# A gated cross-attention block: first loads asked for alone, and the statistics of group 1 moved behind the low parts of A

## What was changed

SyncE asks for group 0 and Wk, ScalarE for Wq and the columns; then SyncE waits until both halves of Wq and Wk are in, and asks for the rest, with the mask and the rows now in its own queue. ScalarE loads the table for the exponential with a small Tanh of its own before the first high part, and takes the gates' Tanh behind the first two high parts. On VectorE `statistics(1)` and `mean_var(1)` stand behind the low parts of A and of the latents and the first copy of T.

```diff
@@ block.sync
             for n in range(2):
                 pairs = slice(NC // 2 * n, NC // 2 * (n + 1))
                 sp.dma_start(w_qk[:, 1, pairs, :], wkT[:, pairs, :]).then_inc(wqk_in[n], 16)
+            for n in range(2):
+                sp.wait_ge(wqk_in[n], 32)
+            sp.dma_start(mask_u8[:, :, :].rearrange("p b f -> p (b f)"),
+                         mask.partition_broadcast(P)).then_inc(mask_in, 16)
             sp.dma_start(raw[:, GB:2 * GB, :], kv_in[:, GB:2 * GB, :]).then_inc(raw_in[1], 16)
             for i, w in enumerate((wvT, wo)):
                 sp.dma_start(w_vo[:, i, :, :], w).then_inc(wvo_in, 16)
+            sp.dma_start(row[:, :, :], rows).then_inc(rows_in, 16)
             sp.dma_start(raw[:, 2 * GB:NB, :], kv_in[:, 2 * GB:NB, :]).then_inc(raw_in[2], 16)
             sp.dma_start(x1[:, :, :], x_in).then_inc(x_in_done, 16)
@@ block.scalar
+            def load_exp_table():
+
+                act.wait_ge(half_done, 1)
+                act.activation(gelu_table[:, :], minus_half[:, 0:1], ACT.Tanh)
+
...
             act.dma_start(col[:, :], cols).then_inc(cols_in, 16)
-            act.dma_start(row[:, :, :], rows).then_inc(rows_in, 16)
-            act.dma_start(mask_u8[:, :, :].rearrange("p b f -> p (b f)"),
-                          mask.partition_broadcast(P)).then_inc(mask_in, 16)
+            load_exp_table()
+            a_hi_part(0)
+            a_hi_part(1)
             act.wait_ge(cols_in, 16)
             act.activation(tanh_g[:, :], col[:, G_XATTN:G_FFN + 1], ACT.Tanh).then_inc(gates_done, 1)
-            a_hi_part(0)
-            a_hi_part(1)
             kv_transposed(0)
             a_hi_part(2)
             a_hi_part(3)
@@ block.vector
             standardise(0)
-            statistics(1)
-            mean_var(1)
             a_lo_part(0)
             a_lo_part(1)
             lat_lo(0)
             a_lo_part(2)
             a_lo_part(3)
             t_first(1)
+            statistics(1)
+            mean_var(1)
             variance(1)
             t_first(3)
             standardise(1)
```

## What the kernel has to compute

```python
x = x + tanh(g_xattn) * xattn(ctx, mask, layernorm(x), gm, bm, gl, bl, Wq, Wk, Wv, Wo)
x = x + tanh(g_ffn) * ffn(layernorm(x), U1, V1, b1, U2, V2, b2)

def xattn(features, masks, latents, ...):      # per batch: 64 features, 64 latents, 128 wide, 16 heads of 64
    kv_input = concat([layernorm(features) * gm + bm, lat], axis=1)      # lat = layernorm(latents) * gl + bl
    q, k, v = lat @ Wq, kv_input @ Wk, kv_input @ Wv
    return softmax(q * SCALE @ k.T, masked) @ v @ Wo

def ffn(x, U1, V1, b1, U2, V2, b2):
    return gelu(x @ U1 @ V1 + b1) @ U2 @ V2 + b2
```

## Baseline

| what | before |
|---|---|
| time, median of 3 runs (lowest to highest) | 160.42 us (159.11 to 160.91) |
| span of the profiled execution, slowest core (core 2) | 158.7 us |
| spans of the eight cores | 154.5 to 158.7 us |
| TensorE matmul busy | 143.3 us (90%) |
| ScalarE, VectorE, GpSimd busy | 115.7 us (73%), 110.7 us (70%), 68.7 us (43%) |
| moved by DMA | 5.09 MB |
| matmul busy, core 2, 28 to 40 us and 40 to 60 us | 12.00 of 12 us, 18.86 of 20 us |

### One profiled run, no edit

One profiled execution on the slowest core, in us unless ns is written; L12 is line 12 of the kernel. 1 busy time (PEld: TensorE's weight loads), 2 busy tenths in 40 slices (PEclk: granted clock), 3 DMA queues, 4 the chain that ended last, 5 costly groups with the idle time before them and its releaser, 6 DMA issues.

```text
span 158.7 us, 3049 instructions; the slowest of 8 cores (154.5 to 158.7 us)
## 1 busy us (share of the span) xinstructions
PE 143.3 (90%) x1060; PEld 128.5 (81%) x1060; DVE 110.7 (70%) x280; ACT 115.7 (73%) x400; POOL 68.7 (43%) x76
## 2 busy tenths in 40 slices
PE   6466299999999799999999999999999998999882
PEld 2164399899988799999999999999988997899441
DVE  1140929678899689989486858798789867445842
ACT  0308032899999999998899989796798996664650
POOL 1020239247633628664252726339844757011400
PEclk9999759999999999999999999999999999999998
DMA  4997930000000000000000000000000000000012
GB/s 89 237 124 169 366 120 4 0 4 0 4 0 0 0 0 4 0 2 0 4 0 0 4 0 2 2 2 4 0 0 0 4 0 0 0 4 0 0 66 66
DMA packets 3150, 5.09 MB, mean 32 GB/s; under 512 B 608, under 2 KB 1760, under 8 KB 3136
## 3 DMA queue, kind: packets, MB, share of 16 engines
q1 hardware_dynamic: 2416, 4.05, 9.3%
q10 hardware_dynamic: 720, 0.86, 2.6%
HBM read 4.38 MB, written 0.52 MB: 31 GB/s over the span
## 4 chain that ended last, share of the span: by engine, by line
PE 75%; DMA 9%; ACT 6%; DVE 5%; issue 2%; SPq 1%; DVEq 0%; ACTq 0%
PE bank L363 16%; PE bank L306 14%; PE bank L307 13%; PE bank L308 12%; DMA raw<-kv_in 9%; PE bank L400 7%; PE bank L438 5%; ACT probs L679 4%; PE bank L313 3%; PE bank L481 1%; PE bank L508 1%; PE bank L494 1%; DVE pt_lo L899 1%; ACT w_qk L722 1%; DVE a_lo L862 1%
## 5 line engine op out<-in xcount | busy, mean ns | idle before, releaser
L1147 POOL TENSOR_TENSOR probs<-probs,rsum 128x512 f32<-128x512 f32 x32 | 33.2, 1042 | 48.3 <-DVE rsum L894 48.1
L679 ACT ACTIVATE probs<-bank,neg_max 128x128 f32<-128x128 f32 x128 | 45.9, 393 | 3.3 <-DVE neg_max L887 3.3
L363 PE MATMUL bank<-kvT,tT 128*128 128x128 f32 x256 | 33.4, 276 | 0.0
L363 PEld LDWEIGHTS bank<-kvT,tT 128*128 128x128 f32 x256 | 31.6, 191 | 1.2
L679 ACT ACTIVATION_READ_ACCUMULATOR probs<-bank,neg_max 128x1 f32 x128 | 29.8, 233 | 0.0
L662 ACT ACTIVATE tT<-bank 128x512 f32<-128x512 f32 x28 | 17.3, 619 | 13.6 <-PE bank L308 13.3
L306 PE MATMUL bank<-latT_hi,a_hi 128*128 128x256 f32 x64 | 21.5, 336 | 5.2 <-DVE latT_lo L857 5.2
L899 DVE TENSOR_TENSOR pt_lo<-bank,pt_hi 128x512 fp32r<-128x512 f32 x32 | 21.5, 677 | 1.7 <-ACT pt_hi L685 1.6
L887 DVE TENSOR_REDUCE neg_max<-bank 128x4 f32<-128x512 f32 x32 | 22.0, 689 | 0.8
L685 ACT ACTIVATE pt_hi<-bank 128x512 fp32r<-128x512 f32 x32 | 20.0, 642 | 0.2 <-PE bank L400 0.2
L882 DVE TENSOR_TENSOR bank<-bank,mask_add 128x256 f32<-128x256 f32 x32 | 13.6, 424 | 8.5 <-PE bank L363 8.4
(11 more groups left out here) (100 smaller groups left out, 279.8 us busy)
## 6 DMA issues: line engine op xcount, KB each, us to landing
w_qk<-wqT ACTq DMA_DIRECT2D x2, 256.0 KB, 6.1
raw<-kv_in SPq DMA_DIRECT2D x2, 256.0 KB, 10.0
w_qk<-wkT SPq DMA_DIRECT2D x2, 256.0 KB, 8.5
w_vo<-wvT SPq DMA_DIRECT2D x1, 512.0 KB, 13.7
w_vo<-wo SPq DMA_DIRECT2D x1, 512.0 KB, 14.9
raw<-kv_in SPq DMA_DIRECT2D x1, 512.0 KB, 15.6
x<-x_in SPq DMA_DIRECT2D x1, 512.0 KB, 16.2
out<-raw SPq DMA_DIRECT2D x3, 128.0 KB, 1.9
```

What stands on the lines that cost most here:

```text
L363: mm = pe.matmul(sc_bank[h][:, n * P:(n + 1) * P], tT[:, g % 2, k, 2 * c:2 * c + 2, :].rearrange("p h q -> p (h q)"), kvT[:, g % 2, k, :], ...
L679: mm = act.activation(probs[:, e, c, :], sc_bank[h][:, n * P:(n + 1) * P], ACT.Exp, bias=neg_max[:, e, c:c + 1], accum_out=sums[:, e, c:c ...
L1147: pool.tensor_tensor(v, v, rsum[:, s % 2, HB * h:HB * (h + 1)].unsqueeze(2).to_broadcast([P, HB, KV]), ALU.mult).then_inc(probs_done, 1)
```

## On the chip

New time over old: 0.9898, so faster.

The changed kernel took 158.43 us (median of 5 runs, 157.57 to 159.78) against 160.13 us before (5 runs, 159.11 to 160.91): ratio 0.9898, 95% interval 0.9855 to 0.9941. It is about 1% faster; the forecast was 154.0 us, within 151.2 to 157.2. The ratio leaves out one run after, 159.78 us, in which the cores of one die ran longer at a lower granted clock. The profiled execution took 159.1 us, with a span of 157.2 us on its slowest core, again core 2.

What follows compares the result with a forecast made beforehand. The entry was taken to bound the kernel where the change acts. Slowest core: 158.7 - 4.3 - 1.5 - 1.0 = 151.9 us, taken as 152.3; plus 1.7 to the timed median: 154.0 us, range 151.2 to 157.2.

Steps and rivals of the forecast that it cites:

- About 4.3 us come back: Entry, first product of T: with group 1's statistics behind the low parts it needs only folds and low parts; 4.3 us.
- What is gained before [28 us] should be carried to the end: After about 28 us the slowest core's TensorE has hardly an idle tenth, so earlier gains should last to the end.
- Another 1.5 us: Entry, first loads: asked for alone, they should be there near 7.5 us, group 0 near 5.7 us; 1.5 us gained.
- I count 1 us back: TensorE after its wait: half clock costs some 2 us until 24 us, of which 1 us was counted back.
- Group 1 should land near 13 us, just before its statistics are now wanted: Late loads, set against the gains: group 1, asked for some 6 us later, should land near 13 us.
- the loads' term: Entry: the 1.5 us expected from asking for the first loads alone, with group 0 landing near 5.7 us.

## Afterwards

### Why the prediction was wrong

The direction was right and the mechanism it began with too, but the time was 158.43 us where 154.0 was forecast. The main cause: behind the wait that the change removed, a second one stood ready, the standardising of group 1 on VectorE, which TensorE needs for its transposes of group 1, and GpSimd's work on group 0 stretched it. When GpSimd held that work back until group 1 was standardised, the changed kernel took 155.96 us (ratio to before 0.9767 instead of 0.9898). The same hold on the kernel before changed nothing (ratio 0.9992), so the wait began to cost time through the change. That is some 2.1 us (1.3% of 160) of the 4.4 us that were missing.

- "About 4.3 us come back", as VectorE no longer stands for group 1 ahead of the low parts. The mechanism was right, and TensorE's wait of 4.29 us is gone. The first product of T started at 15.38 us instead of 18.64 on the slowest core (3.3 us; the folds ahead of it ended 1.1 us later than before) and at 14.17 instead of 17.53 on the median core (3.4 us). With VectorE's part of the change alone the median start was 14.79 us.
- "What is gained before [28 us] should be carried to the end": this step failed. On the slowest core, core 2, 3.3 us were gained at the first product, 4.9 us at the first scores (20.67 us instead of 25.57), 3.6 us at the transposes of group 1, and only 1.5 us at the scores of the second element (31.68 us instead of 33.21). In between the standardising took 3.12 us instead of 2.06 us, TensorE stood 1.02 us for it and 0.5 us more for the copies of T that VectorE has behind it, and a second stretch at half clock, from 27.0 to 30.4 us, came after that. From the scores of the second element on, the gain is carried: from there every core needed 125.3 to 126.0 us to its end, in all seven profiles. The prediction followed the first product and stopped there; it never asked which engine TensorE would wait for next. The moved statistics, the variance, GpSimd's power and the standardising make one chain, whose end the transposes of group 1 need. On core 2 it was hidden before the change behind the products of T, which ran at half clock up to 24.4 us. But the trace of the kernel before shows it on cores 3 and 6, where the low parts were not waited for. There TensorE stood, from 12 to 32 us (total, times, longest, on each of the two), for the standardising and for a copy of T:

```profile
PE bank L326 <- DVE kv L851: 0.8, 1, 0.8
PE bank L363 <- DVE tT L873: 0.5, 1, 0.5
```

- "Another 1.5 us" from loads asked for alone: nothing was found. Group 0 landed at 8.26 us on the slowest core where 5.7 was expected. Over the cores, the median landing was 6.7 to 7.1 us in the three profiles with the first loads alone, and 7.2 to 7.5 us in the four without. What this gave was lost again: with VectorE's order and GpSimd's hold, the kernel took 155.69 us without the loads' part and ScalarE's order and 155.96 us with them, ratios 0.9779 and 0.9767. With these two alone, and VectorE's old order, it was slower, 162.31 us. The estimate took the rate of the first two slices before (89 and 237 GB/s) as one that fewer loads would have to themselves; after the change these slices moved 46 and 155 GB/s.
- "I count 1 us back" from the half clock: at first it was more. From the first product to the first scores the slowest core took 5.29 us instead of 6.93. The second fall of the clock took it away again there: 24 matmuls from 28 to 32 us, against 36 with GpSimd held back.
- "Group 1 should land near 13 us, just before its statistics are now wanted": it was asked for 8.6 us later than before on core 2, not 6, and landed at about 17.5 us. By luck that cost nothing: VectorE came to it only at 18.33 us, and on no core of the changed kernel did it stand for it.

What is left open: of the 4.4 us missing, 2.1 us are the new wait and 1.5 us the loads' term; some 0.8 us were not assigned. What took the new wait away took the second fall of the clock with it, so their shares are not told apart. The two go together: none of the eight cores has that fall in the two kernels of the new order with GpSimd held back, one has it in the changed kernel, five with VectorE's order alone; and in four of the five runs of the changed kernel the core that ended last was the one with the lowest mean granted clock (0.963 to 0.966). But the idle time alone does not decide it: core 6 of the changed kernel stood 1.6 us for the standardising and 0.5 us for the copies, longer than core 2 with 1.0 and 0.5 us, without that fall. No run varied the idle time by itself.

### What to carry to other kernels

When a wait is taken off an engine, follow what was moved until its result is used, and price the next wait on the same engine with the neighbours that will now run beside it: here the piece that mattered next was known, and two of its four parts ran at a quarter of their speed. The cores that lack the first wait can show the next one ahead of the change: two of eight did. Asking for the first loads alone also delays the second ones; count both ends, and expect no gain from a rate that the trace shows for a fuller queue. And set a profile beside the spans of other runs before reading a gain from it: between the two profiles the median core gained 3.2 us, between the runs 1.6 us.

### What the hardware showed that was not expected

- VectorE and GpSimd: a standardising piece of 342 ns, 128x128 f32 from SBUF to SBUF, took 1,287 ns when it began at 21.07 us on core 2, just behind a GpSimd instruction of 128x512 that ran from 21.00 to 22.28 us; it ended 0.08 us after that instruction. The second stretched piece, 22.88 to 24.19 us, ended 0.08 us after GpSimd's next of that size (22.84 to 24.11 us). The Trainium skill, "SBUF — State Buffer", section "Who interferes with whom", says that a VectorE instruction of this kind in a two-port mode and a GpSimd instruction exclude each other, and that the one that comes first holds the pair of ports for its whole length. For these two pieces the trace agrees, down to the end times, and holding GpSimd back brought all four pieces to 342 ns; that they ran in a two-port mode is not shown by itself. For a smaller GpSimd instruction it does not: beside one of 128x128 that is recorded from 22.26 to 22.87 us, a piece ran from 22.29 to 22.71 us in 421 ns, so it was not kept out for that one's whole length.
- A printed clock can be one that was never recorded. The windows of TensorE on core 7 of the kernel before (stretch, sum, busy and matmuls, granted clock, DMA share, GB/s):

```profile
20.00:24.00 4.00, 4.00 (x20) 1.00 0.26 71
24.00:28.00 4.00, 4.00 (x35) 1.00 0.01 4
```

The view has the full clock (2.4 GHz) throughout, yet the products of T ran at 0.21 us each up to about 24.5 us and at 0.12 us behind that, as on core 2, where the record shows half (1.2 GHz) for the slow pace. The trace of core 7 has no record of the clock before 24.50 us, and the view counts what is not recorded as full. The Trainium skill, "TensorE: Matmul & The Clock Gate", section "Seeing it yourself", warns that the recorded events of the clock are not always to be trusted; here those of the start are missing, and the spacing of the matmuls is the safer reading. The stretches of core 2 that are read above lie behind its first clock records (14.15 us before the change, 6.52 us after).
